# Layer 1 of a two-layer graph attention kernel: both score halves in a row, the norm and the reciprocal on GpSimd, a chained add-min for the negated max, five of sixteen copies on VectorE

### Which function is being tuned?

```python
def _L1_gnn_ref(x, adj, in_proj_w, in_proj_b, out_w, out_b):
    ...
    mask = jnp.where(adj[0] == 0, jnp.float32(NEG), jnp.float32(0.0))
    ...
    scores = jnp.einsum('bhnd,bhmd->bhnm', q, k) / jnp.sqrt(jnp.float32(D))
    scores = scores + mask[None, None]
    attn = jax.nn.softmax(scores, axis=-1)
    out = jnp.einsum('bhnm,bhmd->bhnd', attn, v)
    out = out.transpose(0, 2, 1, 3).reshape(B, N, E)
    return out @ out_w.T + out_b
...
x = _layernorm(x + _L1_gnn_ref(x, adj, ...), axis=-1)
```

### What was edited?

The four heads keep their order. What moves: TensorE issues both score halves after turn 1, and turn 2 comes after them. VectorE's masked add now forms the negated sum and keeps a running minimum: the second half starts from the minimum of the first, so it waits for it, and its result is the negated maximum; the separate instruction that combined and negated is gone, and the exponential has scale -1. The reciprocal (as a power of -1), the widening, the addition of epsilon and the finished norm go from VectorE to GpSimd, in the order widen, norm, residual. In head 2 of each tile the copy of group 3 goes from ScalarE to VectorE. Renamed tiles, one constant of -1 and the tail after the last tile are left out of the diff.

```diff
...
-        COPIES = ("ADAA",) * HEADS
+        COPIES = ("ADAA", "ADAA", "ADAD", "ADAA")
...
+                spares = [pool.alloc_register(f"l1_spare{k}") for k in range(2)]
+
+                def ahead(*values):
+
+                    for spare, value in zip(spares, values):
+                        if not static(value):
+                            pool.reg_mov(spare, pool.to_reg(value))
+                    return [value if static(value) else spare for spare, value in zip(spares, values)]
+
                 def residual(i, p, n):
...
-                def root(i):
+                def widen(i, p):
+                    pool.wait_ge(prob_done, i * HEADS + HEADS)
+                    nc.gpsimd.tensor_tensor(inv_sum[:], row_sum[p][:], c["inverse"][:], ALU.pow).then_inc(inv_done, 1)
+                    inverted, read = ahead(i + 1, i)
+                    pool.wait_ge(c["made"], 2)
+                    pool.wait_ge(inv_done, inverted)
+                    if not (static(i) and i == 0):
+                        pool.wait_ge(wide_turned, read)
+                    nc.gpsimd.tensor_copy(inv_wide[:], inv_sum[:].unsqueeze(2).broadcast_to([P, HEADS, HD])).then_inc(wide_done, 1)
+
+                def norm(i, p, n):
+                    wait_apart(pool, c, mv_done, i + 1)
+                    nc.gpsimd.tensor_scalar(var_eps[:], mean_var[:, 1:2], EPS, None, ALU.add).then_inc(eps_done, 1)
                     pool.wait_ge(eps_done, i + 1)
                     nc.gpsimd.tensor_tensor(rstd[:], var_eps[:], c["half"][:], ALU.pow).then_inc(rstd_done, 1)
-
-                residual(0, 0, 1)
-                residual(1, 1, 1)
-                with pool.Fori(1, TILES // 2) as g:
+                    rooted, stored = ahead(i + 1, 16 * (n - 1))
+                    pool.wait_ge(c["made"], 2)
+                    pool.wait_ge(rstd_done, rooted)
+                    if not (static(i) and i < 2):
+                        pool.wait_ge(out_stored[p], stored)
+                    nc.gpsimd.tensor_scalar(normed[p][:], z[:], mean_var[:, 0:1], rstd[:], ALU.subtract,
+                                            ALU.mult).then_inc(normed_done, 1)
+
+                def step(i, p, n):
+                    if not (static(i) and i == 0):
+                        widen(i - 1, 1 - p)
+                    if not (static(i) and i < 2):
+                        norm(i - 2, p, n - 1)
+                    residual(i, p, n)
+
+                for i in range(4):
+                    step(i, i % 2, i // 2 + 1)
+                with pool.Fori(2, TILES // 2) as g:
                     for p in range(2):
-                        residual(g * 2 + p, p, g + 1)
-                        root(g * 2 + (p - 2))
-                root(TILES - 2)
-                root(TILES - 1)
+                        step(g * 2 + p, p, g + 1)
+                widen(TILES - 1, 1)
+                norm(TILES - 2, 0, TILES // 2)
+                norm(TILES - 1, 1, TILES // 2)
...
                         turn(i, h, 1)
                         if more:
                             score(*ahead, 0)
+                            score(*ahead, 1)
                         turn(i, h, 2)
-                        if more:
-                            score(*ahead, 1)
                         turn(i, h, 3)
                         if h == 0 and not (static(i) and i == 0):
                             turn_wide(i - 1)
...
             @block.scalar
             def _(act):
                 def probabilities(i, p, h):
-                    act.wait_ge(neg_max_done, i * HEADS + (h + 1))
+                    act.wait_ge(part_done, i * (2 * HEADS) + (2 * h + 2))
                     if h == 0 and not (static(i) and i < 2):
                         act.wait_ge(inv_done, i - 1)
-                    nc.scalar.activation(t[:, h, :], t[:, h, :], ACT.Exp, bias=neg_max[:, h:h + 1],
+                    nc.scalar.activation(t[:, h, :], t[:, h, :], ACT.Exp, bias=neg_max[:, h:h + 1], scale=-1.0,
                                          accum_out=row_sum[p][:, h:h + 1]).then_inc(prob_done, 1)
...
                     if half == 0 and not (static(i) and i == 0):
                         dve.wait_ge(turned, i * (HEADS * GROUPS) + ((h + 1) * GROUPS - HEADS * GROUPS))
                     wait_apart(dve, c, scored, i * (2 * HEADS) + (2 * h + half + 1))
+                    if half == 1:
+                        dve.wait_ge(part_done, i * (2 * HEADS) + (2 * h + 1))
                     cols = slice(half * HALF, (half + 1) * HALF)
                     nc.vector.tensor_tensor_reduce(
-                        out=t[:, h, cols], in0=scores[:, cols], in1=mask[p][:, cols], scale=1.0, scalar=-3.0e38,
-                        op0=ALU.add, op1=ALU.max, accum_out=part_max[:, h, half:half + 1]).then_inc(part_done, 1)
-
-                def negate(i, h):
-                    dve.wait_ge(part_done, i * (2 * HEADS) + (2 * h + 2))
-                    nc.vector.tensor_scalar(neg_max[:, h:h + 1], part_max[:, h, 0:1], part_max[:, h, 1:2], -1.0,
-                                            ALU.max, ALU.mult).then_inc(neg_max_done, 1)
+                        out=t[:, h, cols], in0=scores[:, cols], in1=mask[p][:, cols], scale=-1.0,
+                        scalar=part_min[:, h:h + 1] if half else 3.0e38, op0=ALU.add, op1=ALU.min,
+                        accum_out=(neg_max if half else part_min)[:, h:h + 1]).then_inc(part_done, 1)
 
...
-                def invert(i, p):
-                    dve.wait_ge(prob_done, i * HEADS + HEADS)
-                    nc.vector.reciprocal(inv_sum[:], row_sum[p][:]).then_inc(inv_done, 1)
-                    dve.wait_ge(inv_done, i + 1)
-                    if not (static(i) and i == 0):
-                        dve.wait_ge(wide_turned, i)
-                    nc.vector.tensor_copy(inv_wide[:], inv_sum[:].unsqueeze(2).broadcast_to([P, HEADS, HD])).then_inc(wide_done, 1)
-
                 def add_residual(i, p):
                     dve.wait_ge(projected, i + 1)
                     dve.wait_ge(res_done, i + 1)
+                    if not (static(i) and i == 0):
+                        dve.wait_ge(normed_done, i)
                     nc.vector.tensor_tensor(z[:], misc[:, P:2 * P], res[p][:], ALU.add).then_inc(z_done, 1)
...
-                def add_eps(i):
-                    dve.wait_ge(mv_done, i + 1)
-                    nc.vector.tensor_scalar(var_eps[:], mean_var[:, 1:2], EPS, None, ALU.add).then_inc(eps_done, 1)
-
-                def norm(i, p):
-                    add_residual(i, p)
-                    moments(i)
-                    gather_moments(i)
-                    add_eps(i)
-
-                def finish_norm(i, p, n):
-                    dve.wait_ge(rstd_done, i + 1)
-                    if not (static(i) and i < 2):
-                        dve.wait_ge(out_stored[p], 16 * (n - 1))
-                    nc.vector.tensor_scalar(normed[p][:], z[:], mean_var[:, 0:1], rstd[:], ALU.subtract,
-                                            ALU.mult).then_inc(normed_done, 1)
 
...
                         if h == 0:
                             if not (static(i) and i < 2):
                                 divide(i - 2)
-                            if not (static(i) and i == 0):
-                                invert(i - 1, 1 - p)
                         behind = not (static(i) and i < 2)
...
                             masked(*ahead[:3], 0, ahead[3])
                         if behind and h == 2:
                             moments(i - 2)
-                        if behind and h == 3:
-                            add_eps(i - 2)
                         for k in mine[1:]:
                             copy_blocks(i, p, h, k)
                         if more:
                             masked(*ahead[:3], 1, ahead[3])
-                            negate(ahead[0], ahead[2])
-                        if behind and h == 3:
-                            finish_norm(i - 2, p, g)
 
                 for h in range(2):
                     for half in range(2):
                         masked(0, 0, h, half, 1)
-                    negate(0, h)
                 for i in range(4):
...
```

More of the change, by code:

```diff
@@ L81, in constants @@
         b_qk=sb("b_qk", [D, 2]), b_q=sb("b_q", [D, 1]), b_v=sb("b_v", [P, D]), b_out=sb("b_out", [P, D]),
-        half=sb("half", [P, 1]), minus1=sb("minus1", [P, 1]), high=sb("high", [P, 1]), ones=sb("ones", [P, 1]),
+        half=sb("half", [P, 1]), minus1=sb("minus1", [P, 1]), inverse=sb("inverse", [P, HEADS]), high=sb("high", [P, 1]), ones=sb("ones", [P, 1]),
         general=sb("general", [1, 1], I32),
@@ L107, in _ @@
             pool.memset(c["minus1"][:], -1.0)
+            pool.memset(c["inverse"][:], -1.0)
             pool.memset(c["high"][:], 0.0)
@@ L876, in layer1 @@
         t = sb("t", [P, HEADS, N])
-        part_max = sb("part_max", [P, HEADS, 2])
+        part_min = sb("part_min", [P, HEADS])
         neg_max = sb("neg_max", [P, HEADS])
@@ L902, in layer1 @@
```

(7 more changed lines are left out.)

### What does the profiler show before the change?

How to read it: one execution, slowest core, us unless ns; L and a number is a source line. 1 busy time by engine, 2 the same in 40 slices (tenths; PEclk the granted TensorE clock), 3 DMA queues, 4 the chain that set the end, 5 groups by cost and what they waited for, 6 DMA issues and landing times.

```text
span 3489.9 us, 111341 instructions
## 1 busy us (share of the span) xinstructions
PE 3346.2 (96%) x36119; PEld 2787.2 (80%) x36246; DVE 2692.1 (77%) x6181; ACT 2902.0 (83%) x4108; POOL 645.9 (19%) x1419
## 2 busy tenths in 40 slices
PE   6999999999999997999999999999999999999999
PEld 5788888888888886788788788787787787887887
DVE  5766666666666664888888888888888888888887
ACT  5777877787778785899899899899898898898997
POOL 2433333333334343000000000000000000000000
PEclk9999999999999998999999999999999999999999
DMA  6877777777677765313213213213213213213211
GB/s 212 256 229 224 221 231 209 234 214 231 199 241 205 243 201 151 93 52 77 77 52 80 74 57 80 68 57 81 67 57 85 64 56 85 64 55 87 69 50 37
DMA packets 506579, 447.28 MB, mean 128 GB/s; under 512 B 52849, under 2 KB 462961, under 8 KB 490097
## 3 DMA queue, kind: packets, MB, share of 16 engines
q1 hardware_dynamic: 506480, 446.25, 44.2%
HBM read 325.72 MB, written 120.32 MB: 128 GB/s over the span
## 4 chain that ended last, share of the span: by engine, by line
PE 56%; issue 3%; DMA 0%; DVE 0%; SPq 0%; ACT 0%; POOL 0%; DVEq 0%; POOLq 0%
PE l_blocks_ L1068 27%; PE l_av_ L1084 15%; PE l_scores_ L1052 13%; PE l_misc_ L1099 2%; PE l_misc_ L1093 0%; DMA l_keys_<-kept_stacks 0%; DVE l_pt_ L1203 0%; POOL l_rstd_ L1030 0%; SPq L937 0%; ACT l_t_ L1144 0%; DMA l_q_<-kept_stacks 0%; ACT l_pt_ L1149 0%; DVE l_z_ L1225 0%; SPq L944 0%; DVE l_t_ L1192 0%
## 5 line engine op out<-in xcount | busy, mean ns | idle before, releaser
L1192 DVE CUSTOM_DVE_ANT_0 l_t_<-l_scores_,l_mask_ 128x1024 f32<-128x1024 f32 x1024 | 1221.6, 1213 | 42.9 <-DMA l_mask_<-kept_mask 20.1
L1068 PE MATMUL l_blocks_<-c_ident,l_t_ 128*128 128x128 f32 x8192 | 1177.5, 276 | 33.8 <-DVE l_pt_ L1203 31.8
L1068 PEld LDWEIGHTS l_blocks_<-c_ident,l_t_ 128*128 128x128 f32 x8192 | 923.5, 141 | 297.0 <-ACT l_pt_ L1149 176.5
L1149 ACT ACTIVATE l_pt_<-l_blocks_ 128x512 f32<-128x512 f32 x1536 | 855.2, 591 | 231.7 <-PE l_blocks_ L1068 231.6
L1144 ACT ACTIVATE l_t_<-l_t_,l_neg_max_ 128x2048 f32<-128x2048 f32 x512 | 1023.7, 1999 | 23.9 <-DVE l_neg_max_ L1198 23.7
L1052 PE MATMUL l_scores_<-l_keys_,l_q_ 96*128 96x512 f32 x2048 | 735.1, 440 | 25.6 <-DMA l_keys_<-kept_stacks 23.3
L1084 PE MATMUL l_av_<-l_pt_,l_v_ 128*32 128x128 f32 x16384 | 558.8, 278 | 0.0
L515 PE MATMUL l_av_<-l_xv_,l_pt_ 128*128 128x128 f32 x4096 | 533.0, 278 | 0.7 <-DVE l_pt_ L748 0.7
L1203 DVE COPY l_pt_<-l_blocks_ 128x512 f32<-128x512 f32 x512 | 354.0, 691 | 192.3 <-PE l_blocks_ L1068 191.0
L515 PEld LDWEIGHTS l_av_<-l_xv_,l_pt_ 128*128 128x128 f32 x4096 | 487.1, 192 | 12.0 <-DVE l_pt_ L748 0.9
L1084 PEld LDWEIGHTS l_av_<-l_pt_,l_v_ 128*32 128x32 f32 x16384 | 420.2, 110 | 87.3 <-issue 86.5
(11 more groups left out here) (82 smaller groups left out, 2613.6 us busy)
## 6 DMA issues: line engine op xcount, KB each, us to landing
l_adj_<-adj SPq DMA_DIRECT2D x128, 1024.0 KB, 6.0
l_mask_<-kept_mask SPq DMA_DIRECT2D x128, 512.0 KB, 3.5
kept_stacks<-l_qk_ SPq DMA_DIRECT2D x384, 128.0 KB, 5.1
kept_xt<-l_prep_ SPq DMA_DIRECT2D x127, 256.0 KB, 6.1
l_q_<-kept_stacks SPq DMA_DIRECT2D x1536, 16.0 KB, 1.6
l_keys_<-kept_stacks SPq DMA_DIRECT2D x96, 256.0 KB, 5.4
l_q_<-kept_xt SPq DMA_DIRECT2D x128, 128.0 KB, 4.3
kept_x1v<-l_x1v_ SPq DMA_DIRECT2D x128, 128.0 KB, 5.4
```

The costliest lines, as they stand in the source:

```text
L1068: last = nc.tensor.transpose(blocks[:, (g % 2) * BANK + k * P:(g % 2) * BANK + (k + 1) * P], t[:, h, m * P:(m + 1) * P], c["ident"][:])
L1149: nc.scalar.activation(pt[p][:, h, g * BLOCKS:(g + 1) * BLOCKS, :].rearrange("p m n -> p (m n)"), blocks[:, (g % 2) * BANK:(g % 2 + 1) * B ...
L1192: nc.vector.tensor_tensor_reduce(out=t[:, h, cols], in0=scores[:, cols], in1=mask[p][:, cols], scale=1.0, scalar=-3.0e38, op0=ALU.add, op1 ...
```

### How long did it take before?

| what | value |
|---|---|
| time, median of 3 runs | 3492.84 us |
| span of the profiled execution | 3489.9 us |
| TensorE matmuls, busy | 3346.2 us (96%) |
| TensorE weight loads, busy | 2787.2 us (80%) |
| VectorE, busy | 2692.1 us (77%) |
| ScalarE, busy | 2902.0 us (83%) |
| VectorE, busy in 2000 to 2500 us (layer 1) | 433.0 us |
| GpSimd, busy | 645.9 us (19%) |
| masked half with its maximum, VectorE, L1192 | 1213 ns each |
| negated maximum, VectorE, L1198 (500 us stretch of layer 1) | 214 ns each |
| copy of a turned group, VectorE, L1203 | 691 ns each |
| copy of a turned group, ScalarE, L1149 | 591 ns each |
| exponential of a row, ScalarE, L1144 | 1999 ns each |
| reciprocal, widening (500 us stretch), VectorE | 168 ns, 227 ns |
| adding epsilon, finished norm (same stretch), VectorE | 149 ns, 338 ns |

### What happened to the run time?

The kernel now needs 0.73% more time.

The changed kernel takes 3517.06 us (median of 4 runs, 3512.72 to 3519.17) against 3490.44 us before (4 runs, 3487.12 to 3495.16, one more than before the prediction). The ratio is 1.0073 with a 95% interval of 1.0057 to 1.0090: the change costs about 25 us. The profiled execution has a span of 3517.4 us (its own time is 3519.17 us).

A forecast was written before the change was run, and what follows sets the result against it. It took layer 1 as bound by TensorE and ScalarE together, barely by TensorE. Gaining 0.3 and losing 0.2 us a tile nets 13 us over 128 tiles; with 4 us at boundaries, 17 us: 3476 us, range 3440 to 3508.

The forecast's parts named there:

- This step of the prediction: Head 2, once a tile: without the negation but with the moved copy and a wait, the exponential comes about 0.2 us late.
- Both score halves in a row should remove TensorE's bubble before turn 2: Layer 1 heads: load waited 0.21 us, 0.1 counted; credited 0.05 us in heads 2 and 3, 0.1 in 0 and 1.
- the prediction's own sum: Net 0.1 us a tile, 13 us over 128 tiles, plus 4 us at seven graph boundaries: 17 us gained.
- A second reading: Layer 1, ordinary head: ScalarE's own loop could be only some 0.05 us shorter than the head's 3.86 us, limiting the gain.
- The way to the other side that was named: Head 2's copy holds up the next head's second score half: 0.5 us a tile against 0.3 gained, 3518 us; slower 0.22.
- credited 4 us at the graph boundaries: Norm goes ahead of the residual on GpSimd but widening behind it: 0.5 us on each of seven boundaries, 4 us.

### Why was the prediction wrong?

The change slowed the kernel by about 25 us (3490.44 to 3517.06 us, ratio 1.0073, 1.0057 to 1.0090), where a gain of 17 us, to 3476 us, had been forecast.

**The main cause is the fifth copy on VectorE, in head 2.** With that copy alone given back to ScalarE the changed kernel took 3491.6 us, ratio 0.9994 to the kernel before; with it moved to head 1 it took 3491.5 us; and the kernel before with nothing but this copy moved took 3530.91 us, ratio 1.0114. In head 2 the copy stands in front of the second masked half. In the trace of the changed kernel the negated maximum is therefore ready only at 2415.43 us, while ScalarE could have begun the exponential at about 2415.32, 0.50 us after its copy; it begins at 2415.47. Everything that closes the loop follows: ScalarE's copy of group 2, TensorE's next turn, ScalarE's next copy. The ordinary tile is 15.93 us with the copy and 15.77 us without it: 0.16 us, 127 times, is 20 us, and 6 us lie at the graph boundaries.

**This step of the prediction held.** It said that the copy would make that exponential about 0.2 us late once a tile (its own terms give 0.15). Measured: 0.15 us late, 0.16 us a tile.

**The step that failed: "Both score halves in a row should remove TensorE's bubble before turn 2", credited with 0.3 us a tile, 38 us in all.** With the new order alone on the kernel before, the tile fell from 15.81 to 15.76 us and the time from 3493.24 us (its neighbour runs) to 3488.27 us, ratio 0.9981 (0.9970 to 0.9993): 0.05 us a tile, a sixth of the credit. The 0.21 us of idle time before turn 2 was idle time of the weight loads. By the trace the matmuls of the score half ran until about 2404.54 us and that load started at 2404.31, so it was no bubble of TensorE, and the stretch from the scores to the values takes 1.99 us in the new order against 2.02 us in the old. That a load can go ahead under running matmuls is what the Trainium skill describes (TensorE: Matmul & The Clock Gate, "Step-by-step: what each phase is for"); the trace agrees, in that removing a wait of 0.21 us in the load row moved the values by 0.03 us only. With 0.05 us instead of 0.3, the prediction's own sum would have come out slower: 0.15 us a tile lost, 19 us, less 4 us at the boundaries, about 3508 us. The rest of the way to 3517 us is at the boundaries (6 us lost instead of 4 gained) and at the end (3 us, not in the sum), less 5 us because the copy cost 0.16 and not 0.2 us a tile.

**A second reading hid this.** TensorE and ScalarE close one loop in which each has a small wait for the other: TensorE 0.20 us before the turn, ScalarE 0.29 to 0.31 us before its copy. The prediction took TensorE's next load, which starts 0.09 us behind the end of ScalarE's copy, as the sign that ScalarE was nearly as binding as TensorE, and so gave ScalarE's loop as the limit of the gain. With the fifth copy in head 1, ScalarE was one copy lighter there and the time did not fall (3491.53 us). TensorE's 0.20 us stay in the undisturbed heads of every variant; they grew (0.26, 0.31, 0.50 us) where the exponential was late. In an undisturbed head they are likely the time that TensorE itself takes behind the values: the same 0.20 us stands before the projection's weights, where the profile names no engine that was waited for. That is argued, not shown.

**The way to the other side that was named had the right place and the wrong mechanism.** As the strongest way to a slower kernel the prediction had the copy hold up the second score half, now asked for earlier, at 0.5 us a tile, which gave 3518 us. That wait exists (0.24 us), but with the old order put back into the changed kernel it almost vanished and the time stayed, 3518.08 us. What is left in both kernels is the late exponential: 0.15 us late and 0.14 us late. That the number hit the measured time is chance.

**GpSimd's part.** The prediction credited 4 us at the graph boundaries and did not count the end. At the boundaries TensorE's wait moved from one place to another and kept its length, 30.7 us in seven waits against 31.8 us. At the end the reciprocals are on the path. GpSimd's power took 1.03 us where VectorE's reciprocal took 0.17 us, and it stood behind the norm and residual of earlier tiles in GpSimd's order, so that it began 4.9 us after the row sums were ready. TensorE waited 2.26 us instead of 0.76 us, and its last 128 value matmuls then took 5.37 us at a granted clock of 0.68, against 3.70 us at 1.00. That made the end some 3 us longer. Only the wait is a sure price: with the fifth copy in head 1 TensorE waited the same 2.26 us and the 128 matmuls took 3.70 us. Over the whole kernel the variant with the new order and the chain but nothing moved to GpSimd was 3.4 us faster than the one with GpSimd's part as well (3488.2 and 3491.6 us, with overlapping intervals). Moving 0.88 us of instructions a tile from VectorE to GpSimd gained nothing that can be seen. The rest of the change did soften the copy, which costs 0.16 us a tile beside it and 0.33 us alone on the kernel before. The four dropped negations (0.21 us each) are the likely reason, since one of them stood right in front of the late exponential and the offloaded work did not.

What stays open is why TensorE's slow clock lasts longer behind the boundary stalls in the changed kernel. In windows of 8 us behind the seven stalls the granted clock averages 0.66 there and 0.77 with the copy given back, which is 6 us in all.

### What carries over to other kernels?

Idle time in the row of weight loads is a bubble of TensorE only if the matmuls are idle too: measure the distance between two fixed points of the stream, as from scores to values, before crediting it. Work can be moved to an engine with spare time for free or at a price depending on where in its order it lands. Find, for each place, by how much the engine's next result is ahead of the one who waits for it, and set the moved duration against that, less what falls into waits: with the copy on ScalarE it was 0.42 us in head 2 and 0.88 us in head 1, and the copy of 0.69 us on VectorE cost 25 us in the one and nothing in the other. Here an offload from an engine off the critical path gained nothing by itself, and where the other engine's order put it late, at the end, it cost time.

### What did the runs show of the hardware?

- The second masked half, whose starting value is read from a column in memory, took 1282 ns; the first half, with the constant in the instruction, 1210 ns. Between them lay 0.17 us of waiting that was not there before the change, when the second did not depend on the first and followed at once.
- GpSimd's power over 128x4 took 1030 ns and over 128x1 577 ns; VectorE's reciprocal over 128x4 took 168 ns. The finished norm (128x128, two scalars for each row) took 803 ns on GpSimd and 338 ns on VectorE, 2.4 times as long, while the widening took 290 ns against 227 ns. The Trainium skill (GPSIMD Engine Reference, "4.1 Engine selection") has GpSimd about 2 times slower than VectorE for elementwise work on two inputs and roughly at line rate on one. The widening agrees roughly with the latter; the norm, which has one full-size input, does not.
- After a stall of 4.39 us at a graph boundary TensorE ran at a granted clock of 0.50, its lower level: 32 value matmuls took 1.94 us instead of 1.08 us. After the wait of 2.26 us at the end the same 128 value matmuls took 5.37 us in the changed kernel, 5.10 us with the fifth copy given back, and 3.70 us with it in head 1.
